# Megakernel of two transformer calls and a recurrence: clamp to GpSimd, one scaling to ScalarE, last down product turned afterwards, settling operations out, orders and banks remade

### Which function is being tuned?

```python
def ffn_ref(x, ...):                       # called twice
    for l in range(2):
        h = shift_token(x)                 # second half of the features from the token before
        q, k, v = split(h @ wqkv[l])       # 128 -> 3 x 512, 8 heads of 64
        q = q / clip(norm(q), 1e-12) * q_scale[l]      # per token and head; k likewise
        q, k = rotary_xpos(q, k)
        o = local_attention(q, k, v)       # windows of 64: own and the one before
        x = x + o @ wo[l]
        h = shift_token(x)
        h = layernorm(h) * ln_g[l] + ln_b[l]
        a, g = split(h @ w1[l] + b1[l])    # 128 -> 2 x 341
        x = x + (a * gelu(g)) @ w2[l] + b2[l]
    return x

x = x + 0.5 * ffn_ref(layernorm(x), ...)
x = x + recurrence(layernorm(x), ...)      # gates, cumulative products and sums along tokens
x = x + 0.5 * ffn_ref(layernorm(x), ...)
```

### What does the change do?

- The clamp of the square sums is a stage of GpSimd (`clamp`) in place of DVE's second operation in `square_sums`.
- The scaling of `w1` by the layer norm's gain is two operations of ScalarE (`gain_of_w1`) in place of two of DVE.
- The down product of a call's second layer is made as in the first, features on the partitions and 256 columns wide. DVE adds `Ym` into a new buffer `after` (in the space of `w_in`), PE turns the sum (`turn_x`), and DVE adds half of it to `xs` (`x_after`).
- All `settle` memsets of DVE and the product with ones on PE are gone.
- The numbers of all four lists of places and of `BANK` are different.

```diff
@@ PE_AT (every list of ACT_AT, POOL_AT, DVE_AT and BANK is remade in the same way) @@
-    UNIT: dict(qk="1 2 8 10 17 27 48 53 72 82 102 116 130 140 156 166 209 213 219 223 254 256 266 275 290 307 320 333 "
-                  "339 345 353 374",
+    UNIT: dict(qk="1 2 9 14 20 26 31 56 77 85 102 113 128 134 152 167 214 221 224 226 248 256 266 284 289 319 322 336 "
+                  "343 349 361 373",
...
+    LAST: dict(turn_x="162 187 206 223 390 420 426 428")}
...
+               gain_of_w1="20")}
...
+    LAST: dict(x_after="139 162 185 210 355 379 383 385")}
...
+        after = w_in[:, 0:2 * WIDE].rearrange("p (a s n) -> p a s n", a=2, s=SEQS)
...
-        def settle(eng):
-            n = next(scratch_turn) % 8
-            eng.memset(scratch[:, n:n + 1], 0.0)
@@ PE, scores @@
-                pe.matmul(banks[two[0]][:, 0:64], ones_bf[:], ones_bf[:, 0:64], start=True, stop=True)
@@ PE, down @@
-                if not p.last:
-                    for c in range(NCH):
...
-                else:
-                    for s in range(SEQS):
-                        o = banks[bank][:, P * s:P * (s + 1)]
-                        for c in range(NCH):
-                            rows = rows_down(c)
-                            if s == 0:
-                                pe.wait_ge(dv_gg, NCH * p.m + c + 1)
-                            pe.matmul(o, gT[0:rows, p.par, c, P * s:P * (s + 1)], w2[0:rows, p.layer, c, :],
-                                      start=(c == 0), stop=False)
-                        pe.matmul(o[:, 0:HALF], Ym[:, s, p.cols], cst[:, 0:HALF], start=False, stop=False)
-                        m = pe.matmul(o[:, HALF:P], Ym[HALF:P, s, p.cols_up], cst[HALF:P, HALF:P], start=False, stop=True)
+                for c in range(NCH):
+                    rows = rows_down(c)
+                    pe.wait_ge(dv_gg, NCH * p.m + c + 1)
+                    m = pe.matmul(banks[bank][:, 0:WIDE], w2[0:rows, p.layer, c, :], gT[0:rows, p.par, c, :],
+                                  start=(c == 0), stop=(c == NCH - 1))
                 m.then_inc(pe_w2, 1)
-                read[bank] = (dv_y, p.m + 1)
+                read[bank] = (dv_R, p.ended + 1) if p.last else (dv_y, p.m + 1)
+
+            def turn_x(p):
+                pe.wait_ge(dv_R, p.ended + 1)
+                turn(bank_of("turn_x", p.ended), [after[:, p.par, s, :] for s in range(SEQS)], pe_x, (dv_y, p.m + 1))
@@ ScalarE @@
             def norms(u):
-                act.wait_ge(dv_sum, u.n + 1)
+                act.wait_ge(po_cl, u.n + 1)
...
+            def gain_of_w1(p):
+                act.wait_ge(set_b1, 1)
+                for l in range(LAYERS):
+                    m = act.activation(w1[:, l], w1[:, l], ACT.Copy, scale=small[:, S_LNG + l:S_LNG + l + 1])
+                m.then_inc(set_w1, 1)
@@ GpSimd @@
+            def clamp(u):
+                pool.wait_ge(dv_sq, u.n + 1)
+                pool.tensor_scalar(ss[:, u.par], ss[:, u.par], 1e-24, None, ALU.max).then_inc(po_cl, 1)
@@ DVE, square_sums @@
-                dve.wait_ge(dv_sq, u.n + 1)
-                dve.tensor_scalar(ss[:, u.par], ss[:, u.par], 1e-24, None, ALU.max).then_inc(dv_sum, 1)
@@ DVE, row_least (and mid_stats, mid_aggr, stats, aggregate) @@
                 dve.wait_ge(load_m, 16)
-                settle(dve)
@@ DVE, result @@
                 if p.last:
-                    x = xs[:, :, p.tile, :]
-                    m = dve.scalar_tensor_tensor(out=x, in0=by_seq(o[:, 0:WIDE]), scalar=0.5, in1=x, op0=ALU.mult,
-                                                 op1=ALU.add)
+                    dve.wait_ge(pe_x, due(p.ended - 1))
+                    dve.wait_ge(set_lo_next, 1)
+                    for rows, cols in halves(p):
+                        m = dve.tensor_tensor(after[rows, p.par], o[rows], Ym[rows, :, cols], ALU.add)
+                    m.then_inc(dv_R, 1)
...
+            def x_after(p):
+                dve.wait_ge(pe_x, p.ended + 1)
+                x = xs[:, :, p.tile, :]
+                dve.scalar_tensor_tensor(out=x, in0=by_seq(banks[bank_of("turn_x", p.ended)][:, 0:WIDE]), scalar=0.5,
+                                         in1=x, op0=ALU.mult, op1=ALU.add).then_inc(dv_y, 1)
@@ DVE, norm_of_w1 @@
-                for l in range(LAYERS):
-                    m = dve.tensor_scalar(w1[:, l], w1[:, l], small[:, S_LNG + l:S_LNG + l + 1], None, ALU.mult)
-                m.then_inc(set_w1, 1)
+                m.then_inc(set_b1c, 1)
```

More of the change, by code:

```diff
@@ L1 @@
 from contextlib import ExitStack
-from itertools import count
 import numpy as np
@@ L34 @@
 PAIRS = UNITS // SEQS
-UNIT, PAIR, BETWEEN, NORMS, ONCE = range(5)
+UNIT, PAIR, BETWEEN, NORMS, ONCE, LAST = range(6)
 PE_AT = {
-    UNIT: dict(qk="1 2 8 10 17 27 48 53 72 82 102 116 130 140 156 166 209 213 219 223 254 256 266 275 290 307 320 333 "
-                  "339 345 353 374",
[L40 to L67, removed]
@@ L68 @@
-ACT_AT = {
[L69 to L94, removed]
@@ new lines @@
+    UNIT: dict(qk="1 2 9 14 20 26 31 56 77 85 102 113 128 134 152 167 214 221 224 226 248 256 266 284 289 319 322 336 "
+                  "343 349 361 373",
+               values="4 5 12 18 21 30 34 57 81 94 104 116 130 146 159 171 220 222 225 227 253 260 271 287 302 328 "
+                      "335 346 348 363 368 377",
+               turn_q="3 13 22 29 41 55 63 70 88 89 115 125 141 145 169 183 218 230 237 254 261 281 282 301 321 329 "
+                      "338 347 360 365 376 391",
+               turn_k="8 17 27 35 47 60 68 84 95 106 118 131 143 158 168 193 228 236 245 258 274 285 294 299 317 330 "
+                      "342 355 364 374 387 394",
+               scores="10 25 32 38 52 66 71 91 98 110 124 136 147 163 172 194 231 238 251 263 277 292 296 307 324 334 "
+                      "345 359 370 379 392 397",
+               probs_0="16 33 37 49 61 73 92 100 108 119 133 142 165 170 188 201 233 242 255 267 280 297 305 312 331 "
+                       "339 354 367 380 383 400 404",
+               probs_1="19 36 42 50 69 75 93 107 112 127 140 151 166 176 189 203 235 243 259 270 286 300 306 314 333 "
+                       "341 357 369 381 389 401 405",
+               times_v0="23 39 44 53 72 78 96 103 120 123 148 153 173 180 191 204 240 246 264 272 288 303 309 316 350 "
+                        "352 371 384 395 402 406 409",
+               times_v1="24 40 45 54 74 79 97 111 121 129 149 154 174 181 192 205 241 247 265 273 290 304 310 318 351 "
+                        "353 372 385 396 403 408 410",
+               turn_o="28 43 48 58 80 83 101 114 126 135 155 157 179 184 196 207 244 250 268 276 293 308 313 320 356 "
+                      "358 375 388 399 407 413 414"),
@@ new lines @@
+    PAIR: dict(out_proj="46 62 86 117 137 161 186 208 252 279 311 325 362 393 412 417",
+               mid="51 65 90 122 139 164 190 210 257 283 315 327 366 398 416 419",
+               norm_T="59 76 99 132 150 175 195 212 269 291 323 337 378 411 421 423",
+               hidden="64 82 105 138 156 178 198 215 275 295 326 340 382 415 422 425",
+               down="67 87 109 144 160 185 202 219 278 298 332 344 386 418 424 427"),
+    BETWEEN: dict(x_T="177 197 213 229",
+                  gates="182 199 217 232",
+                  back="200 211 234 249"),
@@ new lines @@
+    NORMS: dict(y0_T="0 6 7 15 209 216 239 262"),
+    ONCE: dict(bias_of_w1="11"),
+    LAST: dict(turn_x="162 187 206 223 390 420 426 428")}
+ACT_AT = {
+    UNIT: dict(squares="7 10 18 24 34 40 50 61 75 82 96 105 115 122 136 145 183 190 200 210 221 231 239 248 254 274 "
+                       "279 292 297 304 312 320",
+               values="9 14 27 30 31 39 42 58 78 89 97 108 117 129 141 149 193 194 195 199 222 227 238 253 265 282 "
+                      "289 300 302 314 318 329",
+               norms="11 19 28 35 46 51 63 76 83 95 103 111 123 132 142 159 191 202 211 220 233 243 249 256 268 280 "
+                     "290 299 309 316 326 332",
+               copy_q="8 32 33 38 47 56 65 74 84 85 107 112 125 135 147 158 188 201 209 223 228 246 247 263 276 283 "
+                      "294 301 311 319 324 336",
+               copy_k="17 29 36 43 52 64 67 81 90 99 109 118 127 140 146 164 197 208 218 225 240 251 258 261 273 284 "
+                      "296 306 313 321 333 337",
+               exps_0="23 41 45 54 62 71 87 93 101 110 120 128 143 148 161 172 204 215 224 234 245 260 266 270 285 "
+                      "293 305 315 327 331 339 341",
+               exps_1="25 44 48 55 68 72 88 100 104 114 126 134 144 152 162 173 205 216 226 237 250 262 267 272 286 "
+                      "298 308 317 328 334 340 342",
+               copy_out="37 49 53 59 77 80 94 106 113 121 137 139 155 157 168 176 217 219 235 242 257 269 271 277 307 "
+                        "310 323 335 338 344 346 347"),
+    PAIR: dict(hi="5 13 16 26 69 86 102 131 179 187 213 230 244 264 288 303",
+               mid_norm="57 70 91 116 130 150 165 180 232 252 275 287 322 343 349 351",
```

(158 more changed lines are left out.)

52 lines of the change are left out of this document (10 added, 42 removed).

### What does the profiler show before the change?

How to read it: one execution, slowest core, us unless ns; L and a number is a source line. 1 busy time by engine, 2 the same in 40 slices (tenths; PEclk the granted TensorE clock), 3 DMA queues, 4 the chain that set the end, 5 groups by cost and what they waited for, 6 DMA issues and landing times.

```text
span 397.5 us, 11009 instructions; the slowest of 8 cores (393.8 to 397.5 us)
## 1 busy us (share of the span) xinstructions
PE 359.1 (90%) x3672; PEld 293.0 (74%) x3672; DVE 332.4 (84%) x1197; ACT 266.6 (67%) x550; POOL 256.8 (65%) x383
## 2 busy tenths in 40 slices
PE   0777899999999999999888688899999999999996
PEld 0556777888788788887666476677888778878874
DVE  3998999989778798969799989999989999967532
ACT  3365465948876985689579865776866976674621
POOL 4579889869665675924356764788776877854210
PEclk9988899999999999999899969999999999999999
DMA  6941010010110210000021100200100220110000
GB/s 168 305 135 29 19 39 2 15 29 15 29 28 2 57 29 15 2 13 2 2 49 25 36 3 2 56 14 15 30 2 2 56 52 6 36 36 2 2 13 26
DMA packets 8871, 13.91 MB, mean 35 GB/s; under 512 B 1264, under 2 KB 3952, under 8 KB 8816
## 3 DMA queue, kind: packets, MB, share of 16 engines
q1 hardware_dynamic: 8816, 13.21, 13.2%
HBM read 5.23 MB, written 0.52 MB: 14 GB/s over the span
## 4 chain that ended last, share of the span: by engine, by line
PE 53%; DVE 23%; issue 11%; ACT 6%; POOL 4%; DMA 2%; DVEq 1%; SPq 1%; ACTq 0%; POOLq 0%
PE banks L523 13%; PE banks L609 7%; PE banks L589 6%; PE banks L573 6%; DVE rsin L973 4%; PE banks L550 4%; DVE rot L973 4%; PE banks L499 4%; DVE ss L980 3%; DVE S L994 3%; PE banks L500 3%; PE banks L501 3%; PE banks L634 3%; POOL S L900 2%; ACT sq L710 2%
## 5 line engine op out<-in xcount | busy, mean ns | idle before, releaser
L878 POOL TENSOR_TENSOR rot<-rot,rsin 128x512 f32<-128x512 f32 x64 | 81.0, 1281 | 19.6 <-DVE rsin L973 19.4
L900 POOL TENSOR_TENSOR S<-S,mn 128x512 f32<-128x512 f32 x64 | 68.0, 1071 | 14.8 <-DVE mn L994 13.9
L994 DVE CUSTOM_DVE_ANT_0 S<-banks,cst,rn 128x128 f32<-128x128 f32 x256 | 72.3, 347 | 5.1 <-issue 3.7
L499 PE MATMUL banks<-wqkv_hi,hT 128*128 128x512 f32 x96 | 44.8, 466 | 7.8 <-POOL hT_lo L871 4.0
L973 DVE TENSOR_TENSOR rot<-banks,rope 128x512 f32<-128x512 f32 x64 | 43.6, 681 | 8.8 <-ACT sq L710 8.6
L746 ACT ACTIVATE PT<-banks 128x512 f32<-128x512 f32 x64 | 37.0, 597 | 20.6 <-PE banks L523 17.1
L710 ACT ACTIVATE sq<-banks 128x512 f32<-128x512 f32 x64 | 35.7, 599 | 19.8 <-PE banks L501 11.7
L695 ACT ACT_TABLE_LOAD x35 | 44.9, 1283 | 4.6 <-POOL Va L866 3.1
L609 PE MATMUL banks<-mT,w 128*128 128x256 f32 (+1 forms) x192 | 45.0, 383 | 1.6 <-ACT mT L689 1.6
L523 PE MATMUL banks<-cst,S 128*128 128x128 f32 x256 | 39.5, 285 | 6.8 <-POOL S L900 4.2
L973 DVE TENSOR_TENSOR rsin<-banks,rope 128x512 f32<-128x512 f32 x64 | 43.5, 680 | 0.0
(11 more groups left out here) (134 smaller groups left out, 855.6 us busy)
## 6 DMA issues: line engine op xcount, KB each, us to landing
Va<-Vb SPq DMA_DIRECT2D x56, 130.0 KB, 2.3
w_in<-in_wqkv SPq DMA_DIRECT2D x3, 256.0 KB, 6.5
w_in<-in_wqkv SPq DMA_DIRECT2D x1, 768.0 KB, 11.8
w<-in_w SPq DMA_DIRECT2D x2, 341.0 KB, 8.0
xs<-in_x SPq DMA_DIRECT2D x4, 128.0 KB, 7.1
wo<-in_wo SPq DMA_DIRECT2D x1, 512.0 KB, 6.4
rope<-in_consts SPq DMA_DIRECT2D x1, 512.0 KB, 11.6
out<-xs SPq DMA_DIRECT2D x4, 128.0 KB, 1.8
```

What stands on the lines that cost most here:

```text
L499: pe.matmul(o, hi, wqkv_hi[:, u.layer, cols], start=True, stop=False)
L878: pool.tensor_tensor(c4[:, heads], c4[:, heads], s4[:, heads, 1::-1, :], ALU.add).then_inc(po_add, 1)
L900: pool.tensor_tensor(s4, s4, least, ALU.subtract).then_inc(po_S, 1)
L994: m = dve.tensor_tensor_reduce(S[:, u.par, half, h % 4, :], banks[bank_of("scores", u.n, e)][:, P * j:P * (j + 1)], mask, rn[:, u.n % 4, h ...
```

### What were the times without the change?

| | |
|---|---|
| measured, median of 3 | 399.06 us (398.65 to 399.24) |
| the profiled execution's own time | 399.27 us |
| its span, slowest core | 397.5 us (cores: 393.8 to 397.5) |
| granted TensorE clock, mean | 0.972 to 0.983 |
| PE busy | 359.1 us, 90% of the span |
| PE weight loads busy (beside PE) | 293.0 us, 74% |
| DVE busy | 332.4 us, 84% |
| ScalarE busy | 266.6 us, 67% |
| GpSimd busy | 256.8 us, 65% |
| DVE, two operations on w1 (L1088) | 4.6 us together |
| GpSimd, one operation on 16 columns (L884) | 203 ns |
| GpSimd, one rotation of 512 columns (L878) | 1281 ns |
| PE, a turn of two tiles, in the chain (L523 x2) | 0.38 us |
| span 100 to 150 us | PE busy 49.6 us, DVE 40.7 us |
| span 200 to 220 us | PE busy 16.5 us, DVE 18.7 us |
| span 340 to 370 us | PE busy 29.6 us, DVE 21.9 us |
| chain that ended last | PE 53%, DVE 23%, issue 11%, ACT 6%, POOL 4% |

### What happened to the run time?

Change in run time: -3.0%.

The changed kernel takes 386.97 us (386.56 to 387.04, four runs) where the kernel before takes 398.86 in the same comparison: a ratio of 0.9696, 95% interval 0.9684 to 0.9707, or 12 us less. The forecast was 385 us with a range of 377 to 393. Executions in the chip's slower state, one of which took 428.3 us, are left out of all times and ratios here.

A forecast was written before the change was run, and what follows sets the result against it. PE and DVE were taken to share the bound: some 11 us from PE's cut plus 10 from DVE's, two thirds of those 21 us paid out, so 399 - 14 = 385 us, range 377 to 393.

The forecast's parts named there:

- two engines share the bound, and both cuts count: Whole span: PE leads about 60%, DVE other stretches; a cut on one alone pays in part, this change cuts both.
- TensorE loses about 15 us: PE's 359.1 us busy time: product with ones saves 6.3 us, eight last-layer down-product pairs save 9 us.
- DVE loses about 20.6 us: DVE's 332.4 us busy time: clamp 15.6, memsets 7.1 and w1 scaling 4.6 us go; additions of 6.7 us come.
- two thirds of the two cuts are paid out, 14 us: Whole kernel: PE's cut gives some 11 us where PE leads, DVE's some 10 elsewhere; 14 of those 21 us expected.
- The 6.7 us of additions: DVE in the last-layer down product: two additions of 0.421 us in each of eight pairs.
- The way to the other side: Between square sums and norms: clamp adds 0.6 us to each of 32 units, 19 us; kernel 404 us; slower chance 0.09.
- The very end gives little: Kernel's end: about 1.3 us of addition and turn eats what the shorter last down product gives.

### Why was the prediction right, and where it missed?

The main cause of the 12 us is work taken off TensorE, most of it by the wider down product of each call's second layer; it is paid out in full only together with a lighter DVE (VectorE) and the new orders. TensorE's busy time fell by 13.7 us (359.1 to 345.4) and the span by 12.3. With the down product alone put back as it was, the kernel took 397.1 us instead of 387.0, and TensorE's busy time rose by 11.2 us for 10.2 us of time. With the clamp alone back on DVE it took 394.5 us, with TensorE's work unchanged. With the product with ones and the memsets back it took 390.9. And with the new operations in the old orders and banks it took 395.0 us against 398.8 before: 3.8 of the 12 us.

The 385 us were near to the measured 387, but in part by luck: two terms were sized wrong in opposite directions, and the remade orders, without which most of the gain is absent, had no term at all.

- **That two engines share the bound, and both cuts count: right.** The clamp's return cost 7.5 us for 17.5 us of DVE's time; TensorE, without rest from 60 to 150 and from 260 to 340 us in the changed kernel (89.98 and 80.00 us busy), then rested 1.1 and 3.2 us there. But it is not a matter of stretches that belong to one engine. In the changed kernel the chain that ended last is 72% TensorE and 10% DVE, and the new down product pays although it gives DVE additions of 6.7 us; what these additions cost by themselves was not tried.
- **TensorE loses about 15 us: 13.7 measured.** The down product was taken from the chain as 1.1 us a pair, 9 in all; put back, it gave TensorE 11.2 us of busy time and the kernel 10.2. The product with ones was taken as its group's 6.3 us; with it and the memsets back TensorE's busy time rose by 2.3 us and the kernel by 3.9. So the first term was too small and the second too large. How far is not known better than to some 4 us, since TensorE's busy time also rose by 4.0 us when only the clamp moved. A group's sum counts spans that lie over those of other groups: TensorE's groups in the kernel before sum to about 530 us, and it was busy 359.1.
- **DVE loses about 20.6 us: 14.2 measured** (332.4 to 318.2). The mis-sized term is the memsets': their group sums to 7.1 us, but with them (and the product with ones) back DVE's busy time rose by 2.2. With 2.2 in place of 7.1 the sum is 15.6 + 2.2 + 4.6 - 6.7 = 15.7. The 6.7 us of additions came as forecast by their group; with the old down product back DVE's busy time fell by 5.0. Part of what is left is in the recurrence, where one group of unchanged operations (the normalised x) went from 4.4 to 5.7 us.
- **That two thirds of the two cuts are paid out, 14 us: the size came out (12), the reason did not.** This is the step that failed. It split the two cuts by which engine leads in which stretch and took two thirds of each; the remade orders stand in no term of the sum. With the new operations in the orders and banks of before TensorE is at rest for 45.5 us against 38.4, and the kernel is at 395.0 us, outside the range. The new orders and banks with the old operations take 408.7 us, 9.9 more than before: they are no improvement in themselves. Where orders and operations belong together TensorE rests 38.4 and 39.8 us; in the two crossed kernels 47.1 and 45.5 (43.1 with the old orders and the clamp left on DVE). That the new orders fit the new durations is read from this pattern; which stage waits less for it was not traced.
- **The way to the other side, a clamp that waits behind GpSimd's operations of 1.28 us: did not come.** In the changed kernel ScalarE waited 2.2 us for the clamp over the whole span. It came in part where its place was crude, in the old orders: 9.8 us of waiting. With the clamp on DVE in the same orders the kernel took 395.5 us, so the wait alone did not make the time; but DVE then carried 15.3 us more, and how much the wait cost stays open.
- **The very end gives little: right.** From the end of the last hidden product to the end of the last addition the chain has 3.9 us before and 3.7 after.

Open: which of the places, or of the banks, make the new orders fit; they were only tried all together. In the old orders the new stages stood where I put them, so 395.0 us is what these orders give with such places, not the least that they could give. The scaling of `w1` on ScalarE was not tried alone.

### What carries over to other kernels?

In this kernel, whose engines follow fixed interleaved lists, the cuts were worth about their length on TensorE only with lists made anew for them: the same operations gave 3.8 us in the old lists and 12 in the new ones, and the new lists with the old operations lost 9.9. So a change of operations and its new order are better judged together, and an undoing of one alone (the down product, 10.2 us) says what it is worth in this order and not in another: the clamp's move was worth 7.5 us in one order, and nothing that the intervals show in the other, where it stood in a place set by hand. To size a cut, look how much of a group lies over its neighbours: 120 memsets sum to 7.1 us, and with them back DVE's busy time rose by 2.2. The whole busy time of one profile has its own limit: TensorE's moved by 4.0 us with no change of its work.

### What was not expected of the hardware?

A DVE operation on 16 columns was dear, and by how much depended on GpSimd. The clamp in the kernel before (minimum, median and maximum of 32, ns), and two of its instances beside GpSimd's operations (start us, length us):

```profile
L983 DVE TENSOR_SCALAR ss<-ss x32: 174/274/1276, 20.9 to 350.8; 128x16 f32<-128x16 f32 x32
```

```profile
111.10 0.28 DVE L983 TENSOR_SCALAR ss<-ss 128x16 f32<-128x16 f32 x1
...
133.18 0.68 DVE L983 TENSOR_SCALAR ss<-ss 128x16 f32<-128x16 f32 x1
```

```profile
108.82 2.52 POOL L878 TENSOR_TENSOR rot<-rot,rsin 128x512 f32<-128x512 f32 x2 [1.62 <-DVE rsin L973]
...
132.56 2.50 POOL L878 TENSOR_TENSOR rot<-rot,rsin 128x512 f32<-128x512 f32 x2
```

The first ends at 111.38, just after GpSimd's second rotation (108.82 + 2.52 = 111.34); the other ends at 133.86, just after the first of two (132.56 + 1.25 = 133.81). All 32 instances go this way: 11 began while GpSimd was idle and took 0.17 to 0.18 us, and 21 began while an operation of GpSimd ran and ended 0.02 to 0.09 us after it. So the clamp takes 174 ns alone and otherwise until GpSimd has finished what it is at: of its 15.6 us, 32 x 0.174 = 5.6 are its own and 10 are this waiting. On GpSimd its median is 253 ns, so the move took 15.6 us from one engine and gave 9.7 to the other, one instance of 1.69 us among them. Most of the time that the move takes off DVE was thus a wait for GpSimd, and not work of DVE.

The Trainium skill, SBUF — State Buffer, section "Who interferes with whom", says that VectorE and GpSimd share a pair of ports which one of them holds for a whole instruction, and that a `tensor_scalar` can be of the kind that needs it. The trace agrees, with the 21 ends above.

TensorE's granted clock fell for longer between the calls. Narrow stretches of the changed kernel:

```profile
210.00:215.00 5.00, 3.64 (x30) 2.79 (x32) 5.00 (x7) 4.01 (x8) 4.92 (x6) 1.00 0.71 161
215.00:220.00 5.00, 2.73 (x42) 1.89 (x33) 4.96 (x24) 4.88 (x9) 2.37 (x6) 1.00 0.26 58
220.00:225.00 5.00, 2.97 (x12) 1.85 (x12) 5.00 (x13) 4.24 (x9) 4.58 (x5) 0.59 0.00 0
225.00:230.00 5.00, 3.28 (x47) 2.61 (x48) 3.77 (x20) 4.24 (x12) 2.58 (x6) 0.50 0.00 0
230.00:235.00 5.00, 5.00 (x49) 4.66 (x48) 4.84 (x10) 3.93 (x6) 4.71 (x6) 0.54 0.00 2
```

TensorE was busy 3.64 and then 2.73 of 5 us while DVE had no rest, and after that it ran at 0.50 to 0.59 of its clock, at or near the lower of its two levels (1.2 of 2.4 GHz), until about 235 us. In the kernel before it was at 0.88, 0.50 and 0.94 in the three stretches from 225 to 240 us. The lower clock came with the new orders and not with the operations: from 200 to 260 us the slowest core has 0.94 in all three kernels with the old orders, and 0.83 to 0.88 in all five with the new ones, of which the old operations have the lowest. The mean of the clock went from 0.972 to 0.960; what this cost was not measured.
